# A two-block conditional network: fp32 fold, expert sums by samples through a DRAM scratch, and u products one tile further ahead

**Profile.** The page is one execution under the profiler, slowest core; times in us unless marked ns, Lnnn a source line. Parts: engine busy times, 40 slices in busy tenths (PEclk is TensorE's granted clock), DMA queues, the critical chain, the costliest instruction groups (busy, mean ns, idle before and its releaser), DMA issues.

```text
span 487.8 us, 7371 instructions
## 1 busy us (share of the span) xinstructions
PE 464.4 (95%) x2079; PEld 286.8 (59%) x2095; DVE 374.7 (77%) x815; ACT 259.2 (53%) x468; POOL 23.8 (5%) x87
## 2 busy tenths in 40 slices
PE   4998999999999999999796999999999999999996
PEld 3465667667677777777553555555555555555553
DVE  5674688887678887677667788888888888888885
ACT  5357778788746775434433434543455445544551
POOL 3000000000000000000000000000000000000000
PEclk9889999999999999999979999999999999999999
DMA  7685468965654555564321354334433444344432
GB/s 250 199 312 178 124 140 213 272 145 143 152 140 110 142 143 148 149 125 127 78 29 33 71 93 102 77 87 91 102 84 80 91 102 96 79 91 91 102 79 88
DMA packets 104345, 60.48 MB, mean 124 GB/s; under 512 B 68723, under 2 KB 92531, under 8 KB 104196
## 3 DMA queue, kind: packets, MB, share of 16 engines
q1 hardware_dynamic: 101700, 51.77, 43.9%
q10 hardware_dynamic: 2624, 8.46, 4.9%
HBM read 28.01 MB, written 8.39 MB: 75 GB/s over the span
## 4 chain that ended last, share of the span: by engine, by line
PE 88%; DVE 5%; DMA 3%; ACT 2%; issue 1%; SPq 1%; ACTq 0%
PE ps L1025 29%; PE ps L1040 15%; PE ps L950 15%; PE ps L981 14%; PE ps L970 5%; PE ps L995 2%; DMA region<-x_all 1%; PE ps L974 1%; PE ps L935 1%; PE ps L923 1%; DVE x_all L733 1%; DVE x1s L728 1%; SPq L317 1%; PE ps L987 1%; DMA x_all<-in_cond_ops 1%
## 5 line engine op out<-in xcount | busy, mean ns | idle before, releaser
L1025 PE MATMUL ps<-up_q,zq_all 128*128 128x464 bf16 (+1 forms) x768 | 156.3, 359 | 2.9 <-DMA zq_all<-region 2.8
L1025 PEld LDWEIGHTS ps<-up_q,zq_all 128*128 (+1 forms) x768 | 86.9, 114 | 67.6 <-issue 5.5
L950 PE MATMUL ps<-weff,xr 128*128 128x512 f32 x384 | 100.7, 411 | 0.1
L567 ACT ACTIVATE region<-region,gst 128x1376 f32<-128x1376 f32 x31 | 44.8, 1446 | 103.6 <-DVE gst L817 103.6
L950 PEld LDWEIGHTS ps<-weff,xr 128*128 128x128 f32 x384 | 73.3, 191 | 25.4 <-issue 9.6
L981 PE MATMUL ps<-x1s,toep 128*128 128x512 f32 x288 | 77.0, 412 | 2.7 <-DVE x1s L728 2.7
L1040 PE MATMUL ps<-down_q,region 128*128 128x512 bf16 (+1 forms) x336 | 78.0, 379 | 1.5 <-ACT region L591 0.5
L802 DVE SCALAR_TENSOR_TENSOR region<-ps,rowdeq,region 128x464 f32<-128x464 f32 (+1 forms) x96 | 66.1, 689 | 3.8 <-PE ps L1025 3.5
L559 ACT ACTIVATE region<-ps,rowdeq 128x464 f32<-128x464 f32 (+1 forms) x96 | 56.5, 633 | 16.3 <-PE ps L1025 16.0
L805 DVE TENSOR_REDUCE gmax<-region 128x1 f32<-128x464 f32 (+1 forms) x96 | 60.5, 631 | 3.3
L981 PEld LDWEIGHTS ps<-x1s,toep 128*128 128x128 f32 x288 | 52.6, 191 | 14.8 <-issue 2.8
(11 more groups left out here) (140 smaller groups left out, 379.2 us busy)
## 6 DMA issues: line engine op xcount, KB each, us to landing
region<-in_xT SPq DMA_DIRECT2D x32, 256.0 KB, 3.0
region<-in_x SPq DMA_DIRECT2D x32, 256.0 KB, 3.1
region<-x_all SPq DMA_DIRECT2D x128, 64.0 KB, 2.2
out<-x_all SPq DMA_DIRECT2D x56, 128.0 KB, 1.7
x_all<-in_fw ACTq DMA_DIRECT2D x4, 688.0 KB, 6.5
zq_all<-in_fw ACTq DMA_DIRECT2D x4, 688.0 KB, 6.1
x_all<-in_fw ACTq DMA_DIRECT2D x5, 512.0 KB, 5.8
x_all<-in_fT SPq DMA_DIRECT2D x4, 256.0 KB, 5.7
```

The source lines that it names most:

```text
L567: nc.scalar.activation(gmag, g[:, u, :], ACT.Copy, bias=MAGIC, scale=gst[:, u, 2:3]).then_inc(gmag_done, 1)
L950: last = mm(o, xr[s][xn][:, r, :], weff[wn][:, r, :], start=(r == 0 and n == 0), stop=(r == PH - 1 and n == 2))
L1025: last = mm(ps[:, bank + half, 0:width], zq_all[:, t, :, r], up_q[half][:, r, c0:c0 + width], start=(r == 0), stop=(r == PH - 1))
```

**Starting point.**

- median of 3 runs: 489.22 us (489.14 to 489.85)
- the profiled execution: 489.58 us, span 487.8 us
- TensorE busy: 464.4 us, 95% of the span
- VectorE / ScalarE / GpSimd busy: 374.7 / 259.2 / 23.8 us
- mean granted TensorE clock: 0.986
- DMA: 60.48 MB, 104345 packets
- TensorE busy in 0 to 11 us: 4.54 us
- in 11 to 24.4 us: 13.37 us, granted clock 0.85
- in 24.4 to 34.3 us: 9.90 us, granted clock 0.86
- in 34.3 to 45 us: 7.72 of 10.70 us
- in 45 to 225 us: 178.57 of 180 us

**Computes.**

```python
# block 0: per-sample mixing of the 32 channels, chosen by a small network
h = gelu(cond @ W0 + b0); h = gelu(h @ W1 + b1)
att = softmax(h @ W2 + b2)                            # 128 samples x 8 experts
agg_w = einsum('bk,koi->boi', att, weight)            # 32x32 per sample
y = einsum('boi,bih->boh', agg_w, x) + (att @ bias_k)[:, :, None]
base = y @ W_base.T + b_base
e0, e1 = y @ enc0.T, y @ enc1.T                       # ranks 32 and 8
decoded = e0 @ (coefs0 * mask0).T + e1 @ (coefs1 * mask1).T   # for 3 experts
x = x + base + 0.5 * fourier_multiply(decoded).sum(axis=0)
# block 1: grouped convolution (9 taps) with a context bias, then a gated FFN
z = conv1d(x, weight, groups=4) + c @ c_weight.T + bias
h = silu(bitlinear(z, w1)) * bitlinear(z, w3)         # hidden 1376, ternary weights
x = x + bitlinear(h, w2)
```

**Change tried.**

- The fold is four plain fp32 products instead of twelve fp32r products of split operands, and stands ahead of the transposition of the attention. ScalarE and VectorE no longer split the Fourier matrix.
- The expert sums have the samples on the partitions: two products of 512 columns instead of eight of 128. ScalarE copies both banks out, one DMA stores them to the DRAM scratch `aggd`, and four DMAs load the mixing weights from it in the layout that sixteen copies of PSUM made before.
- The column sums of `weff` are taken within the first u product, after each quarter.
- The u products run one tile further ahead, and with them the splitting of the input tiles and their loads.
- The Fourier matrix is loaded from ScalarE's queue at the start, and the other early loads are reordered. The convolution taps come as four loads of a block-diagonal array instead of sixteen. The loads of w1 and w3 follow each other early, each as one DMA.
- ScalarE evaluates a GELU of one column before it waits for the conditions. TensorE does six bf16 products (`keep_warm`) whose results are not used.

```diff
 sync (DMA issues)
             sp.dma_start(co_sb, cond_ops).then_inc(ld_cond, 16)
-            sp.dma_start(cr_sb, cond_rows).then_inc(ld_rows1, 16)
-            sp.dma_start(eo_sb, expert_ops).then_inc(ld_exp, 16)
             sp.dma_start(cf_sb, coefs).then_inc(ld_coef, 16)
             sp.dma_start(mk_sb, masks).then_inc(ld_coef, 16)
-            for c in range(PH):
-                sp.dma_start(ft_sb[:, c, :], fT[:, c, :]).then_inc(ld_fold[c], 16)
+            sp.dma_start(cr_sb, cond_rows).then_inc(ld_rows1, 16)
             sp.dma_start(enc_sb, enc).then_inc(ld_wb, 16)
...
+            sp.wait_ge(agg_ev, 2)
+            sp.dma_start(aggd, aggs).then_inc(agg_out, 16)
+            sp.wait_ge(agg_out, 16)
+            for j in range(TB):
+                sp.dma_start(mixc[CH * j:CH * j + CH, :, :],
+                             aggd.rearrange("(t j) (i o) -> j i t o", j=TB, o=CH)[j]).then_inc(ld_mixc, 16)
+            for t in range(2):
+                sp.wait_ge(xr_low, t + 1)
+                sp.dma_start(xt[:, t], xT[t + 2]).then_inc(xt_loaded[t], 16)
...
-                if t + 3 < TILES:
-                    sp.wait_ge(xr_low, t + 2)
-                    sp.dma_start(xt[:, 1 - s], xT[t + 3]).then_inc(xt_loaded[1 - s], 16)
+                if t + 4 < TILES:
+                    sp.wait_ge(xr_low, t + 3)
+                    sp.dma_start(xt[:, s], xT[t + 4]).then_inc(xt_loaded[s], 16)
 gpsimd
-            pool.wait_ge(mix_ev, 16)
+            pool.wait_ge(ld_mixc, 16 * TB)
             for t in range(TILES):
                 build_mix(t)
 scalar
+            for c in range(PH):
+                act.dma_start(ft_sb[:, c, :], fT[:, c, :]).then_inc(ld_fold[c], 16)
+            act.wait_ge(consts, 1)
+            nc.scalar.activation(warm, ident[:, 0:1], ACT.Gelu)
             act.wait_ge(ld_cond, 16)
...
-            for c in range(PH):
-                act.wait_ge(ld_fold[c], 16)
-                nc.scalar.copy(weff[0][:, c, :], ft_sb[:, c, :]).then_inc(fold_high, 1)
...
-            act.wait_ge(aggw_mm, 1)
-            for j in range(TB):
-                mix_copy(nc.scalar.copy, 2, j).then_inc(mix_ev, 1)
-            act.wait_ge(ld_wb, 32)
             weight_load(0, 0)
+            for n in range(2):
+                act.wait_ge(aggw_mm, n + 1)
+                nc.scalar.copy(aggs[:, n * H:(n + 1) * H], ps[:, AGGW_BANK + n, :]).then_inc(agg_ev, 1)
+            weight_load(1, 0)
             for r in range(PH):
                 act.wait_ge(weff_sum, r + 1)
                 nc.scalar.copy(weff[0][:, r, :], wb_sb[:, r, :]).then_inc(weff_high, 1)
-            for j in range(TB):
-                mix_copy(nc.scalar.copy, 3, j).then_inc(mix_ev, 1)
             u_keep(0)
+            x_high(2)
...
                 u_keep(t)
-                if t + 1 < TILES:
-                    x_high(t + 1)
+                if t + 2 < TILES:
+                    x_high(t + 2)
 vector
-            for c in range(PH):
-                dve.wait_ge(fold_high, c + 1)
-                V.tensor_tensor(weff[1][:, c, :], ft_sb[:, c, :], weff[0][:, c, :].bitcast(FP32),
-                                ALU.subtract).then_inc(fold_low, 1)
...
-            dve.wait_ge(aggw_mm, 1)
-            for j in range(2):
-                mix_copy(V.tensor_copy, 0, j).then_inc(mix_ev, 1)
...
-            for j in range(2, TB):
-                mix_copy(V.tensor_copy, 0, j).then_inc(mix_ev, 1)
-            for j in range(TB):
-                mix_copy(V.tensor_copy, 1, j).then_inc(mix_ev, 1)
+            x_low(1)
             dve.wait_ge(colsum_mm, 1)
 tensor
+            def keep_warm(n):
+                ones_block = ident[:].bitcast(BF16)
+                for _ in range(n):
+                    mm(ps[:, 2, :], ones_block[:, 0:P], ones_block[:, 0:P].rearrange("p (one c) -> p one c", one=1)
+                       .to_broadcast([P, PH, P]), start=True, stop=True)
+
+            pe.wait_ge(consts, 1)
+            keep_warm(3)
             pe.wait_ge(ld_cond, 16)
             mm(ps[:, 6, 0:BATCH], w0_sb, cond_sb, start=True, stop=True).then_inc(h1_mm, 1)
...
+            keep_warm(1)
             pe.wait_ge(h1_act, 1)
             mm(ps[:, 6, 128:256], w1c_sb, h1_sb, start=True, stop=True).then_inc(h2_mm, 1)
+            keep_warm(2)
             pe.wait_ge(h2_act, 1)
...
+            pe.wait_ge(cfs_done, 1)
+            for c in range(PH):
+                pe.wait_ge(ld_fold[c], 16)
+                last = mm(ps[0:RANK, 7, :], cfs[:, 0, c * RANK:(c + 1) * RANK], ft_sb[:, c, :], start=(c == 0), stop=(c == PH - 1))
+            last.then_inc(g_mm, 1)
+
             pe.wait_ge(att_done, 1)
...
-            pe.wait_ge(cfs_done, 1)
-            for c in range(PH):
-                pe.wait_ge(fold_low, c + 1)
-                for n, (cn, fn) in enumerate(((0, 0), (0, 1), (1, 0))):
-                    last = mm(ps[0:RANK, 7, :], cfsr[cn][:, c * RANK:(c + 1) * RANK], weff[fn][:, c, :],
-                              start=(c == 0 and n == 0), stop=(c == PH - 1 and n == 2))
-            last.then_inc(g_mm, 1)
-
-            for o4 in range(CH // 4):
-                last = mm(ps[:, AGGW_BANK + o4 // 4, (o4 % 4) * BATCH:(o4 % 4 + 1) * BATCH],
-                          kw_sb[:, o4 * P:(o4 + 1) * P], attT, start=True, stop=True)
-            last.then_inc(aggw_mm, 1)
+            for n in range(2):
+                mm(ps[:, AGGW_BANK + n, :], attT, kw_sb[:, n * H:(n + 1) * H], start=True, stop=True).then_inc(aggw_mm, 1)
...
             through_weff(0)
-            sum_weff()
             through_weff(1)
             mix(0)
+            through_weff(2)
             for t in range(2, TILES):
                 mix(t - 1)
-                through_weff(t)
+                if t + 1 < TILES:
+                    through_weff(t + 1)
```

More of the change, by code:

```diff
@@ L55 @@
 AGGW_BANK = 3
-COLSUM_BANK = 6
+COLSUM_BANK = 7
 WPARTS = (HK + 1) // 2
@@ L158, in build @@
         att = x1_all[:, 13, 312:320]
+        warm = x1_all[:, 13, 320:321]
         ones1 = x1_all[0:1, 13, 384:512]
+        aggs = x1_all[:, 19:21, :].rearrange("p a n -> p (a n)")
         cr_sb = x1_all[0:1, 17:19, :].rearrange("p a n -> p (a n)")[:, 0:COND_ROWS]
@@ L171, in build @@
         cbs = x1_all[:, 16, 448:496].bitcast(BF16).rearrange("p (k n) -> p k n", k=3)
-        cfsr = [part[:].rearrange("p b q -> p (b q)")[:, 0:PH * RANK] for part in x1s]
         toep_raw = zs.rearrange("p b q -> p (b q)")[:, 0:SLOTS * CH].rearrange("p (s c) -> p s c", s=SLOTS)
@@ L179, in build @@
         stage2 = x1_all[:, STAGE0:TILES, :].rearrange("p t n -> p (t n)")[:, 0:HK * H]
+        aggd = nc.dram_tensor("aggd", (BATCH, CH * CH), FP32).ap()
         ps = ctx.enter_context(nc.psum_tensor("ps", [P, 8, 512], FP32))
@@ L188, in build @@
         ld_fold = [sem(f"ld_fold{c}") for c in range(PH)]
-        fold_high, fold_low = sem("fold_high"), sem("fold_low")
-        cfs_high = sem("cfs_high")
         ld_wb = sem("ld_wb")
@@ L204, in build @@
         weff_sum, weff_high = sem("weff_sum"), sem("weff_high")
-        weff_mm, weff_low, mix_ev = sem("weff_mm"), sem("weff_low"), sem("mix_ev")
+        weff_mm, weff_low, agg_ev = sem("weff_mm"), sem("weff_low"), sem("agg_ev")
+        ld_mixc, agg_out = sem("ld_mixc"), sem("agg_out")
         rows_filled = sem("rows_filled")
@@ L254, in weight_parts @@
             return parts + [(HL, stage2[0:HL, (HK - 1) * H:HK * H], down_q[0:HL, HK - 1, :], H)]
[L256 to L261, removed]
         def up_bank(k, u, c):
@@ L273, in _ @@
             sp.dma_start(co_sb, cond_ops).then_inc(ld_cond, 16)
-            sp.dma_start(cr_sb, cond_rows).then_inc(ld_rows1, 16)
-            sp.dma_start(eo_sb, expert_ops).then_inc(ld_exp, 16)
             sp.dma_start(cf_sb, coefs).then_inc(ld_coef, 16)
             sp.dma_start(mk_sb, masks).then_inc(ld_coef, 16)
-            for c in range(PH):
-                sp.dma_start(ft_sb[:, c, :], fT[:, c, :]).then_inc(ld_fold[c], 16)
+            sp.dma_start(cr_sb, cond_rows).then_inc(ld_rows1, 16)
             sp.dma_start(enc_sb, enc).then_inc(ld_wb, 16)
-            for t in range(2):
-                sp.dma_start(xt[:, t], xT[t]).then_inc(xt_loaded[t], 16)
+            sp.dma_start(eo_sb, expert_ops).then_inc(ld_exp, 16)
+            sp.dma_start(xt[:, 0], xT[0]).then_inc(xt_loaded[0], 16)
             sp.dma_start(wb_sb, wbT).then_inc(ld_wb, 16)
+            sp.dma_start(xt[:, 1], xT[1]).then_inc(xt_loaded[1], 16)
+            sp.wait_ge(zeroed, 1)
+            for r in range(PH):
+                sp.dma_start(toep_raw[r:P:PH, PH - 1 + r:PH - 1 + r + TAPS, :], convw).then_inc(ld_conv, 16)
             for t in range(2):
                 sp.dma_start(xs[:, t], x[t].rearrange("p r q -> p (r q)")).then_inc(x_loaded[t], 16)
[L287 to L295, removed]
             sp.wait_ge(cb_done, 1)
@@ L420, in raw_parts @@
                 if w < 2:
-                    return [(stage[w][:, r * HID:(r + 1) * HID], src[:, r, :], r + 1) for r in range(PH)]
```

(84 more changed lines are left out.)

**Predicted.** It took one serial TensorE chain to bound the first 45 us, with TensorE nearly always busy afterwards. Gains of 7.6 us less 3.4 us given back: 489.2 - 7.6 + 3.4 = 485.0 us, range 479.5 to 489.5.

**Outcome.** The kernel now needs 1.4% more time.

The changed kernel takes 496.86 us (median, 494.21 to 498.58) against 489.54 us (489.14 to 490.14) for the kernel before. The ratio is 1.0144, with a 95% interval of 1.0097 to 1.0191. It is slower by 7.3 us, where 485.0 us was forecast. Some executions fall into a slower state of the chip; the ratios leave these out, here one run of 502.12 us and one of 496.53 us among the experiments.

What follows compares the result with a forecast made beforehand.

Steps and rivals of the forecast that it cites:

- table load: In front of the first GELU: the load of 1.28 us moves ahead of the wait, a gain of 1.3 us.
- fold: Fourier-matrix fold in the head: twelve products (5.31 us) become four fp32 ones (3.4 us) that fill the softmax wait; gain 1.9 us.
- column sums: In the head: column sums, 1.05 + 2.02 us, move into gaps of the first u product; gain 1.5 us.
- two waits: With u one tile ahead, 0.73 us before the second mix and 2.18 us before the first convolution go.
- mixing weights that come late: Store to DRAM and scattering loads: arrival near 32 us, first mix only 1 to 2 us earlier, 3.4 us given back.
- the end of the first stage: Last steps of the first stage: one u product less to fill the waits, a cost of up to 1 us.
- The forecast's own worst case: Scatter crawls beside weight loads, next input tile queues behind, first mix at 40 us: about 492 us; slower had chance 0.10.

**Why the forecast of 485 us was wrong.**

The forecast added up 7.6 us of gains in the first 45 us (table load 1.3, fold 1.9, column sums 1.5, two waits 2.9), took 3.4 us off for mixing weights that come late, and named up to 1 us for the end of the first stage.

**The main cause.** The kernel became slower by 7.3 us (496.86 instead of 489.54) for two reasons that add up. First, the mixing weights go through DRAM and come late: with the copies out of PSUM put back alone, the kernel took 493.07 us, 3.8 us less. Second, running the u products one tile further ahead leaves the last step of the first stage without a u product under VectorE's scale chain: with the scale products of that step also moved behind the convolution (and the row operands loaded early, worth 0.2 us by the trace) it took 488.89 us, 4.2 us less again, of which the traces show 2.5 us in that stretch. That is level with the kernel before, not faster: the gains that the forecast expected in the head are missing as well. Its terms for the table load, the fold and the column sums, 4.7 us together, brought nothing. A good part of the loss came as clock: behind the new waits and in the head TensorE stood at half clock for about 24 us instead of 14, by the mean granted clocks of 0.976 and 0.986.

**Mixing weights through DRAM: the right risk, with its terms mis-sized.** The forecast put the weights' arrival at 32 us; they came at 38.4 us, and the first mix started at 38.94 us, 4.6 us later than before, after a wait of 2.33 us. Three terms were off. The store was to start near 18 us; the copies that feed it ended at 20.0 us, and it was issued at 23.5 us, behind six small DMAs on the same queue. It was allowed 4 us and took 9.1 us for 512 KB. The scatter of 4096 small packets was allowed 8.7 us, from a mean of 34 ns per packet, and took less, 5.8 us in all. The 9.1 us are contention: with the load of w3 (2752 KB) issued later the same store landed in 2.9 us. That agrees with the Trainium skill, "DMA: Bandwidth & Descriptors", section "Issuing engines are not separate DMA queues", by which DMAs started from different engines run on the same 16 DMA engines and interleave. It gained nothing, though (498.03 us): in that run the u products ended only at 39.0 us, at the lower clock, and the first convolution then waited 1.92 us for its shuffled tile, likely because the load now ran beside the shuffle. The forecast's own worst case, a first mix at 40 us and about 492 us, came near in the start of the mix, but by a slow scatter, which did not happen, and the kernel was slower still. Slower stood at a chance of 0.10.

**U one tile further ahead: gain right, price wrong.** The forecast gave 2.9 us for the two waits that vanish and at most 1 us for the end of the stage. The waits did vanish. The end cost 4.1 us: 2.66 us of new waiting for the scale chain, and 1.5 us because the granted clock fell to 0.50 (1.2 GHz) behind it, from 244 to 246.5 us, and the convolution took 3.10 instead of 2.38 us and the mix 1.87 instead of 1.02 us. A u product further ahead is no less work; it takes a cover from the end and puts it at the start. Alone, on the kernel before, this part cost 2.4 us (492.01 us, ratio 1.0049, 1.0023 to 1.0074), so here the step that failed is the price of at most 1 us. With only the order of the last step of the changed kernel turned around, the stretch shrank by 2.7 us in the trace, but that total fell by 1.3 us, within the scatter.

**Table load, 1.3 us forecast, nothing gained.** The load did leave the chain. But the conditions came later (TensorE's first use at 4.79 instead of 3.52 us), likely because the Fourier matrix is now loaded from ScalarE's queue at the same time, which no run tests alone. The 2.2 KB of row operands, now queued behind coefficients and masks, held TensorE until 7.52 us, and the unused bf16 products, to which the forecast gave no price, took about 0.9 us more of the chain. The last product before the softmax ended at 11.3 instead of 8.5 us. With the row operands loaded early the fold moved by only 0.2 us, as it then waited for the masks. The forecast never asked what the reordering would delay.

**Fold, 1.9 us forecast, nothing gained.** The four fp32 products took 5.42 us, the twelve fp32r products 5.31. The forecast priced an fp32 product with 0.86 us, a row from a stretch at full clock, and compared it with twelve products whose 0.44 us each are the slow duration. At like clocks the new fold is more work, not less: at the fast duration four fp32 products are 3.44 us, while twelve fp32r products of 512 columns take 2.72 us, as the second u product shows. By its 1.36 us per product the new fold ran in large part at the lower clock too. That the fold fills the softmax wait is true, but it started no earlier (11.19 instead of 11.03 us), since the loads held the chain up.

**Column sums in the gaps, 1.5 us forecast, nothing gained.** There were no gaps. TensorE's two-microsecond windows of the changed kernel (the columns are: stretch, its length, busy time and count of TensorE, of its weight loads, of VectorE, ScalarE and GpSimd, then granted clock, DMA share, GB/s):

```profile
26.00:28.00 2.00, 2.00 (x4) 1.16 (x4) 0.94 (x2) 0.00 (x0) 0.00 (x0) 0.50 1.10 364
...
30.00:32.00 2.00, 2.00 (x6) 1.52 (x6) 0.00 (x0) 0.00 (x0) 0.00 (x0) 0.53 0.65 165
```

and of the kernel before:

```profile
26.00:28.00 2.00, 2.00 (x8) 1.58 (x7) 1.91 (x4) 1.87 (x4) 0.00 (x0) 0.70 1.02 365
28.00:30.00 2.00, 2.00 (x7) 0.83 (x6) 1.84 (x4) 1.25 (x2) 0.00 (x0) 1.00 0.13 41
```

VectorE, for whose effective weight the first u product was to wait, is nearly idle; TensorE itself is the limit, at half clock until 32 us, where the kernel before was back at full clock from 28 us. The one-row bias product, 1.05 us before, took 2.00 us. This stretch is most of why the second u product ended 2.3 us later than before. With the bias product moved behind the column sums the clock was back from 28.5 us and the second u product ended 1.6 us earlier, and the total stayed (497.93 us, 494.13 to 502.12), since the first mix waited for its weights.

**What stays open.** All profiles of the changed kernel and its variants show half clock in a block of 24 products early in the second stage (6.5 instead of 4.81 us), behind a wait of 2.8 us that the kernel before has as well. In the changed kernel 1.0 of these 1.7 us come back, since the first convolution of that stage took 2.48 instead of 3.45 us. Whether the kernel before is spared always or by chance, its single profile can't say. No run has the bias product moved together with the copies out of PSUM, where its 1.6 us could count, and none leaves out the unused bf16 products. What the order of the last step alone is worth in total is not settled either.

**What to carry to other kernels.**

When a pipeline is made one stage deeper, go to its last steps and ask which wait the work that was moved had covered; the gain at the start is paid there, and a clock that falls in the new wait adds to it. A small load or store on the critical path is priced by what else is in flight and what stands ahead of it on its queue, not by its size or a mean per packet. Rows priced at full clock don't hold in a head whose clock is low.

**What the runs showed of the hardware.**

- At the start of a profile TensorE's lower clock is seen in durations and not in the granted clock. In the kernel before, from 11 to 16 us, the fp32r products of 512 columns took 0.44 us each (5.31 us for 12), and 0.23 us later (2.72 us for 12), while the granted clock read 1.00 in both stretches. The Trainium skill, "TensorE: Matmul & The Clock Gate", section "What's actually happening", says that the throttled state is the default and activity releases it; the durations agree, and the granted clock of 1.00 there does not.
- The speed of the head differs from run to run. The four rank-40 products before the first u product took 4.91, 4.99, 7.15 and 7.15 us in four profiles whose TensorE programs are the same up to there; the two of 7.15 us also had the longer folds (6.56 and 6.55 instead of 5.42 and 5.34 us). The kernel before with the u products further ahead ran from 486.99 to 496.53 us in 12 runs.
- A load of 2.2 KB took 5.26 us to land with 1 MB in flight from the other queue. The masks, 60 KB, landed in 6.4 us in the changed kernel and in 7.23 us with the row operands in front of them, but in 2.8 us in the kernel before, which issues that 1 MB on the same queue behind them.
- A plain fp32 product of 128 rows and 512 columns took 0.86 us, an fp32r one 0.23 us (2.72 us for twelve), both at a granted clock of 1.00: splitting by hand into three fp32r products was the cheaper form on TensorE here.
